# An LSTM with an RNN behind it: the weights' preparation shared out anew between two engines

## The diff under test

The warm-up grows from 40 to 84 products and waits for x alone. ScalarE takes row sums of magnitudes (an upper bound of the row's maximum) in place of VectorE's maxima for piece 1 and half of piece 3 of wx0, pieces 1 and 3 of wh0, and the whole of wx1 and wh1. The first piece of wx0 is made in two halves; the prologue's reads on ScalarE are put between the weights' parts it makes; the products with the lower part of a weight come last in each projection, and TensorE waits for upper and lower parts apart, and for wh0 by piece. The second layer's lower parts move to other places in blocks 0 and 1, and the lower parts of x for block 1 move into block 0. x of block 1 is loaded ahead of the bias and wh0. The diff is cut: semaphores, counts and GpSimd's waits are left out.

```diff
@@ -24,7 +24,7 @@
 XB = 3
 YB = 3
 DIRECT = 4
-WARM_UP = 40
+WARM_UP = 84
 Q = BT * N // 2
 KH = C // 2
 HIDDEN_SCALE = 2.0 ** 14
...
@@ -359,11 +362,12 @@
             load_x(0)
             load_weights("wx0")
+            load_x(1)
             sp.dma_start(bias[:, :], biases).then_inc(bias_loaded, 16)
             load_weights("wh0")
             def blocks(k):
-                if k.load_x:
+                if k.load_x and not k.prologue:
                     load_x(k.b + 2)
                 if k.prologue:
...
@@ -432,7 +446,29 @@
             def hi_of_weights(name, n):
                 act.wait_ge(w_scaled, NAMES.index(scale_name(name, n)) + 1)
                 nc.scalar.activation(piece(name, PARTS[name][0], n), piece(name, STAGE[name], n),
-                                     ACT.Copy, scale=scale[scale_name(name, n)]).then_inc(w_hi_ready, 1)
+                                     ACT.Copy, scale=scale[scale_name(name, n)]
+                                     ).then_inc(wh0_hi_ready if name == "wh0" else w_hi_ready, 1)
+
+            def sum_of_wh0(n):
+                act.wait_ge(w_loaded["wh0"][n], 16)
+                nc.scalar.activation(piece("wh0", wh0[1], n), piece("wh0", stage_wh0, n), ACT.Abs,
+                                     accum_out=part_max[scale_name("wh0", n)][:, 1:2]).then_inc(wh0_summed, 1)
+
+            def sum_of_wx1():
+                act.wait_ge(w_loaded["wx1"][0], 16)
+                nc.scalar.activation(wx1[1][:, :, :], stage_wx1, ACT.Abs,
+                                     accum_out=part_max["wx1"][:, :]).then_inc(wx1_summed, 1)
+
+            def sum_of_wh1():
+                act.wait_ge(w_loaded["wh1"][0], 16)
+                nc.scalar.activation(wh1[1][:, :, :], stage_wh1, ACT.Abs,
+                                     accum_out=part_max["wh1"][:, :]).then_inc(wh1_summed, 1)
+
+            def hi_of_wx0_half(half):
+                act.wait_ge(w_scaled, NAMES.index("wx0") + 1)
+                columns = slice(half * 2 * P, (half + 1) * 2 * P)
+                nc.scalar.activation(piece("wx0", wx0[0], 0)[:, :, columns], piece("wx0", stage_wx0, 0)[:, :, columns],
+                                     ACT.Copy, scale=scale["wx0"]).then_inc(w_hi_ready, 1)
             def read_lstm_chunk(k, m):
...
@@ -546,7 +582,14 @@
             last.then_inc(h0_hi_ready, 1)
             hi_of_second_rows(0)
             hi_of_first_rows(0)
-            hi_of_weights("wx0", 0)
+            act.wait_ge(w_loaded["wx0"][1], 16)
+            nc.scalar.activation(piece("wx0", wx0[1], 1), piece("wx0", stage_wx0, 1), ACT.Abs,
+                                 accum_out=part_max["wx0"][:, 1:2]).then_inc(wx0_summed, 1)
+            act.wait_ge(w_loaded["wx0"][G - 1], 16)
+            nc.scalar.activation(piece("wx0", wx0[1], G - 1)[:, KH:C, :], piece("wx0", stage_wx0, G - 1)[:, KH:C, :],
+                                 ACT.Abs, accum_out=part_max["wx0"][:, C:C + 1]).then_inc(wx0_summed, 1)
+            hi_of_wx0_half(0)
+            hi_of_wx0_half(1)
             hi_of_weights("wx0", 1)
             act.wait_ge(bias_loaded, 16)
...
@@ -635,27 +678,44 @@
                     if s > 0 and k.last:
                         read_last_products(s - 1)
-                    if k.prologue and s == 1:
-                        read_chunks(2)
-                        hi_of_weights("wx0", 2)
-                        hi_of_weights("wx0", 3)
-                    if k.prologue and s == 3:
-                        hi_of_weights("wh0", 0)
-                        read_chunks(1)
-                        hi_of_weights("wh0", 1)
-                        read_chunks(len(chunks))
-                        hi_of_weights("wh0", 2)
-                        hi_of_second_rows(1)
-                        hi_of_weights("wh0", 3)
-                        hi_of_first_rows(1)
-                    if k.first and s in (1, 2):
-
+                    read_chunks(len(chunks))
+                    if k.first and s == 0:
+                        sum_of_wh1()
+                    if k.first and s == 1:
                         for n in range(C):
-                            hi_of_weights(("wx1", "wh1")[s - 1], n)
-                            read_chunks(1)
-                    read_chunks(len(chunks))
-
-            run_blocks(blocks)
+                            hi_of_weights("wx1", n)
+                    if k.first and s == 2:
+                        for n in range(C):
+                            hi_of_weights("wh1", n)
+
+            def prologue(k):
+                def read(*chunks):
+                    for m in chunks:
+                        read_lstm_chunk(k, m)
+
+                sum_of_wh0(1)
+                read(0, 1)
+                hi_of_weights("wx0", 2)
+                read(2, 3)
+                sum_of_wh0(3)
+                read(4)
+                hi_of_weights("wx0", 3)
+                read(5, 6)
+                hi_of_weights("wh0", 0)
+                read(7, 8)
+                hi_of_weights("wh0", 1)
+                read(9, 10)
+                hi_of_weights("wh0", 2)
+                read(11, 12, 13)
+                hi_of_weights("wh0", 3)
+                read(14, 15)
+                hi_of_second_rows(1)
+                hi_of_first_rows(1)
+                sum_of_wx1()
+
+            prologue(known_block(-1))
+            for b in range(NB):
+                blocks(known_block(b))
             rnn_tanh(T - 2)
             read_last_products(BT - 1)
             rnn_tanh(T - 1)
...
@@ -684,18 +744,21 @@
             def max_of_piece(name, n):
                 dve.wait_ge(w_loaded[name][n if LOADS[name] == G else 0], 16)
+                rows = piece(name, STAGE[name], n)
+                if name == "wx0" and n == G - 1:
+                    rows = rows[:, 0:KH, :]
                 part = scale_name(name, n)
-                column = n % MAXIMA[part]
-                last = nc.vector.tensor_reduce(part_max[part][:, column:column + 1], piece(name, STAGE[name], n),
+                column = 0 if part in HALVES else n
+                last = nc.vector.tensor_reduce(part_max[part][:, column:column + 1], rows,
                                                AX_XY if LOADS[name] == G else AX_X, ALU.max,
                                                apply_absolute_value=True)
-                if column == MAXIMA[part] - 1:
+                if part in HALVES or n == C - 1:
                     last.then_inc(w_part_maxed, 1)
             def scale_of_weights(name):
                 dve.wait_ge(w_all_maxed, NAMES.index(name) + 1)
                 maxima = [all_max[name][:, i:i + 1] for i in range(MAXIMA[name])]
-                if MAXIMA[name] == C:
+                if MAXIMA[name] >= C:
                     scale_step(nc.vector.tensor_reduce(all_max_whole[:, :], all_max[name][:, :], AX_X, ALU.max))
                     maxima = [all_max_whole[:, :]]
...
@@ -839,22 +911,28 @@
                 nc.vector.scalar_tensor_tensor(z[:, :, :], products[:, :, 0, :], unscale,
                                                z[:, :, :], ALU.mult, ALU.add).then_inc(ready, 1)
-            def second_layer_piece(s, n):
-
-
-                name = ("wx1", "wh1")[s % 2]
-                if s < 2:
-                    max_of_piece(name, n)
-                else:
-                    lo_of_weights(name, n)
-
-            def second_layer_scales(s):
-
-                scale_of_weights(("wx1", "wh1")[s])
+            def second_layer_in_wait(k, s):
+
+                if k.first and s >= 2:
+                    lo_of_weights("wx1", 3 * (s - 2))
+                if k.rnn_first and s == 0:
+                    lo_of_weights("wh1", 2)
+
+            def second_layer_behind(s):
+
+                if s == 0:
+                    scale_of_weights("wx1")
                 if s == 1:
+                    scale_of_weights("wh1")
                     nc.vector.tensor_scalar(rnn_unscale_h[:, :], inv["wh1"], 1.0 / HIDDEN_SCALE, None,
                                             ALU.mult)
                     nc.vector.tensor_tensor(rnn_unscale_first[:, :], inv["wh1"], inv["h0"], ALU.mult)
+                if s == 2:
+                    for n in (1, 2):
+                        lo_of_weights("wx1", n)
+                if s == 3:
+                    for n in range(2):
+                        lo_of_weights("wh1", n)
             def scale_of_y(k):
                 nc.vector.tensor_tensor(unscale_y[:, :], inv_xy[k.b % 3][:, 1:2], inv["wx1"],
...
@@ -890,8 +968,10 @@
                 dve.wait_ge(ig_done, t + 1)
                 add_products(z_ig, ps_ig, unscales[:, 0:1], xz[k.parity][:, 0:2 * C, here],
                              z_lo_ready, 2 * t + 1, z_ig_ready)
-                if k.first:
-                    second_layer_piece(s, 0)
+                if k.first and s == 0:
+                    lo_of_second_rows(1)
+                    lo_of_first_rows(1)
+                second_layer_in_wait(k, s)
                 if k.last:
```

(110 more changed lines are left out.)

## What the kernel has to compute

```python
def lstm(x, h0, Wx, Wh, b):                  # Wx, Wh: 512 x 2048
    xz = jnp.einsum('ntd,dk->ntk', x, Wx) + b
    def step(carry, xz_t):
        prev_h, prev_c = carry
        z = xz_t + prev_h @ Wh
        ai, af, ao, ag = jnp.split(z, 4, axis=1)
        i, f, o = jax.nn.sigmoid(ai), jax.nn.sigmoid(af), jax.nn.sigmoid(ao)
        next_c = f * prev_c + i * jnp.tanh(ag)
        next_h = o * jnp.tanh(next_c)
        return (next_h, next_c), next_h
    ...                                      # scan over the steps, c0 = 0
x = x + lstm(x, cond, L0_Wx, L0_Wh, L0_b)
xw = jnp.einsum('ntd,dh->nth', x, L1_Wx) + L1_b       # L1_Wx, L1_Wh: 512 x 512
x = x + scan(lambda h, xw_t: jnp.tanh(xw_t + h @ L1_Wh), h0=cond, xw)
```

## Baseline

| what | value |
|---|---|
| median of three runs | 1699.47 us |
| profiled execution, its own time | 1699.41 us |
| its span in the trace | 1697.6 us |
| TensorE matmul busy | 1657.6 us (98%) |
| VectorE busy | 1395.8 us (82%) |
| ScalarE busy | 868.4 us (51%) |
| chain that ended last | PE 93%, DVE 4%, issue 1%, ACT 1% |

### Profiler output for the unedited kernel

One profiled execution on the slowest core, in us unless ns is written; L12 is line 12 of the kernel. 1 busy time (PEld: TensorE's weight loads), 2 busy tenths in 40 slices (PEclk: granted clock), 3 DMA queues, 4 the chain that ended last, 5 costly groups with the idle time before them and its releaser, 6 DMA issues.

```text
span 1697.6 us, 70945 instructions
## 1 busy us (share of the span) xinstructions
PE 1657.6 (98%) x32376; PEld 1628.6 (96%) x32376; DVE 1395.8 (82%) x2952; ACT 868.4 (51%) x2116; POOL 18.8 (1%) x42
## 2 busy tenths in 40 slices
PE   5899999999999999999999999999999999999997
PEld 4789999999999999999999999999999999999997
DVE  7888888888888888888888888888888888888877
ACT  4554545555545545555555545545554555554543
POOL 0000000000000000000000000000000000000000
PEclk9999999999999999999999999999999999999999
DMA  7102100000000000000000000000000000000000
GB/s 265 50 14 76 40 15 28 27 28 15 27 15 27 27 28 15 27 15 28 27 28 15 27 16 27 28 27 15 17 26 27 28 26 17 15 28 27 15 15 27
DMA packets 17693, 52.92 MB, mean 31 GB/s; under 512 B 1520, under 2 KB 2160, under 8 KB 17392
## 3 DMA queue, kind: packets, MB, share of 16 engines
q1 hardware_dynamic: 17248, 48.25, 7.9%
q10 hardware_dynamic: 144, 0.13, 0.0%
HBM read 31.60 MB, written 16.78 MB: 28 GB/s over the span
## 4 chain that ended last, share of the span: by engine, by line
PE 93%; DVE 4%; issue 1%; ACT 1%; DMA 0%; POOL 0%; DVEq 0%; POOLq 0%
PE ps_proj L1122 13%; PE ps_proj L1099 12%; PE ps_ig L1110 10%; PE ps_fo L1110 10%; PE ps_ig L1122 9%; PE ps_diff L1122 9%; PE ps_ig L1111 5%; PE ps_fo L1111 5%; PE ps_rnn L1110 5%; PE ps_ig L1114 3%; PE ps_fo L1114 3%; PE ps_rnn L1111 3%; PE ps_ig L1113 2%; PE ps_fo L1113 2%; PE ps_rnn L1114 2%
## 5 line engine op out<-in xcount | busy, mean ns | idle before, releaser
L1110 PE MATMUL ps_ig<-h_parts,wh_hi 128*128 128x128 f16 x3072 | 356.7, 220 | 5.9 <-DVE wh_lo L710 3.9
L1110 PE MATMUL ps_fo<-h_parts,wh_hi 128*128 128x128 f16 x3072 | 354.7, 220 | 0.0
L1111 PE MATMUL ps_ig<-h_parts,wh_lo 128*128 128x64 f16 x3072 | 353.0, 193 | 0.0
L1111 PE MATMUL ps_fo<-h_parts,wh_lo 128*128 128x64 f16 x3072 | 351.2, 193 | 0.0
L1110 PEld LDWEIGHTS ps_ig<-h_parts,wh_hi 128*128 128x128 f16 x3072 | 288.6, 98 | 7.3 <-issue 5.7
L1110 PEld LDWEIGHTS ps_fo<-h_parts,wh_hi 128*128 128x128 f16 x3072 | 287.7, 98 | 0.0
L1111 PEld LDWEIGHTS ps_ig<-h_parts,wh_lo 128*128 128x128 f16 x3072 | 274.6, 98 | 0.0
L1111 PEld LDWEIGHTS ps_fo<-h_parts,wh_lo 128*128 128x128 f16 x3072 | 273.7, 98 | 0.0
L584 ACT ACTIVATE z_ig<-z_ig 128x256 f32<-128x256 f32 x128 | 53.3, 417 | 414.0 <-DVE z_ig L839 414.0
L1114 PE MATMUL ps_ig<-h_parts,wh_hi 128*128 128x128 f16 x1024 | 225.9, 221 | 0.0
L1114 PE MATMUL ps_fo<-h_parts,wh_hi 128*128 128x128 f16 x1024 | 225.3, 220 | 0.0
(11 more groups left out here) (166 smaller groups left out, 5440.3 us busy)
## 6 DMA issues: line engine op xcount, KB each, us to landing
xT<-in_x SPq DMA_DIRECT2D x32, 512.0 KB, 3.5
out<-arena SPq DMA_DIRECT2D x31, 512.0 KB, 2.7
arena<-in_Wx SPq DMA_DIRECT2D x5, 1024.0 KB, 8.4
arena<-in_Wh SPq DMA_DIRECT2D x5, 1024.0 KB, 14.0
spare<-in_Wx SPq DMA_DIRECT2D x8, 512.0 KB, 5.0
out<-arena SPq DMA_DIRECT2D x4, 128.0 KB, 1.9
spare<-in_h ACTq DMA_DIRECT2D x1, 128.0 KB, 4.1
bias<-in_biases SPq DMA_DIRECT2D x1, 10.0 KB, 11.7
```

Of the source, the lines that this page charges most:

```text
L1110: nc.tensor.matmul(whole, hi, both, start=(k == 0), stop=False)
L1111: nc.tensor.matmul(first, lo, upper, start=False, stop=False)
```

## A guess before measuring

Weight preparation on VectorE and ScalarE was taken to bound the kernel up to the first dense recurrence, TensorE later. Sum: 1699.5 - 9.2 (start) - 2.0 (block 0) + 2.2 (block 1) = 1690.5 us, range 1686 to 1695.5.

## Measured

The kernel needs nearly the same time, 0.34% less.

The changed kernel takes 1693.63 us in the median of seven runs (1692.21 to 1693.97), the kernel before 1698.76 us (1698.62 to 1699.72): ratio 0.9966, interval [0.9956, 0.9975]. That is 5.1 us faster; 9 us were forecast. The profiled execution took 1693.97 us, with a span of 1691.8 us where it was 1697.6 us. The seven times lie in two groups, 1692.2 to 1692.3 us and 1693.6 to 1694.0 us, and the profiled execution is the longest of them, so that the difference of the two spans, 5.8 us, is not quite that of the medians.

What follows compares the result with a forecast made beforehand.

Steps and rivals of the forecast that it cites:

- That the preparation of the weights bounds the start, and that time won there stays won: Up to the first dense recurrence VectorE and ScalarE weight preparation binds; later TensorE is nearly always busy, keeping early gains.
- The scale of wx0 at 17.6 us and the first product at 19.5 us: Prologue: scale at 17.6 instead of 20.46 us, first product at about 19.5 instead of 25.09, 5.5 us earlier.
- ScalarE sets the pace, 28.3 us of work, to about 46: Prologue from 17.6 us: eight upper pieces, two row sums, sixteen reads; projections after the first step start 9.2 us earlier.
- The clock in the first step: First recurrence step: granted clock 0.69 before, near full if TensorE hardly pauses; part of the 9.2 us won.
- Block 0 lighter by 2 us: Block 0: the maxima leave VectorE, which was given a gain of 2 us.
- The loss of 2.2 us in block 1: Block 1's step 0: wh1's last two lower parts, 0.66 us each plus gate sums; TensorE waits, about 2.2 us lost.
- The sum: Whole kernel: 1699.5 - 9.2 - 2.0 + 2.2 = 1690.5 us.
- The fear that the row sums on ScalarE would hold sigmoids and reads until the kernel is slower, 1703 us: Row sums, wh1's included, delay ScalarE; TensorE pauses, loses its clock: 1703 us. Slower by over 0.2% had chance 0.03.

## Looking back

### Why the prediction had the direction and half of the size

The main cause of the measured gain is the prologue: with the first layer's part of the change alone the kernel took 1691.16 us, 8.0 us less than before. The second layer's part, as placed, takes 2.5 us of that back by the medians (about 1.1 us in the changed kernel's three shortest executions, 2.5 to 2.8 us in the other four), so that about 5 us remain. The cause of that loss is the place of wh1's last two lower parts: with these alone moved into block 0 the kernel took 1689.89 us, 3.7 us less than the whole change.

- **That the preparation of the weights bounds the start, and that time won there stays won:** held. TensorE's lead at the second block's step 2, 5.9 us, is the 5.8 us of the whole span.
- **The scale of wx0 at 17.6 us and the first product at 19.5 us, as VectorE has fewer maxima:** 18.4 and 19.68 us. VectorE's work was no longer the limit: the last piece of wx0 landed only at 15.6 us, and ScalarE waited 3.4 us for it and VectorE 0.4 us. The start was right, but worth nothing by itself: in the kernel with wh1's parts in block 0, the warm-up put back behind the scale made the first product come 2.7 us later, and the time was 1689.18 us against 1689.89 us.
- **ScalarE sets the pace, 28.3 us of work, to about 46; block 0's projections at 49.5, 9.2 us won:** the last read of the prologue ended at 46.01 and the projections started at 50.30, 8.25 us ahead of before. The step held, within a microsecond, but the end at 46 was partly luck, as its errors cancel: ScalarE began 0.8 us late and stood 0.9 us waiting for the last piece of wh0, and its work was 26.7 us and not 28.3 us, mostly since a read ends 0.1 us into the next instruction and so costs 0.45 us and not 0.55 us. The picture was too simple as well: the chain of waits ran through the load of wh0 to 29.1 us first (its last piece landed at 29.1 us and before at 26.4 us; x of block 1 is now loaded ahead of it), and VectorE was nearly as full (busy for 25.0 us of the 27.8 us from 19.6 to 47.4, ScalarE for 26.9 us). With the maxima of half of wh0 back on VectorE the kernel took 1695.22 us, 1.6 us more than the whole change, although ScalarE had 4.2 us less to do. Two row sums, with the earlier scale that they allow, thus account for 1.6 us of the prologue's 8.0 us. How the rest divides between wx0's row sums, the order of the work and the waits by piece was not tried.
- **The clock in the first step:** held. Before, TensorE paused 3.9 us ahead of it and the step took 8.24 us (50.47 to 58.71), at a granted clock down to 0.50; after, it came without a pause, at 1.00, and took 5.60 us (43.67 to 49.27). That is 2.6 of the 8.25 us.
- **Block 0 lighter by 2 us:** it measured 3.1 us (lead 8.25 us at its first projections, 11.3 us at block 1's first recurrence), and with the second layer's part undone these 3.1 us were gone. The cause given, maxima leaving VectorE, fits the traces: the first gate sum of step 1 began 2.5 us after its products had ended, and now 0.1 us after. It was not tried alone. ScalarE's order of parts and reads is not the cause, being the same in both kernels.
- **The loss of 2.2 us in block 1:** this is the step that failed, mis-sized by more than a factor of two. The wait that it named was right, and so was its price: TensorE waited 2.29 us for wh1's last lower part, 2.5 us of the lead. But the lead shrank by 5.5 us in all (11.3 to 5.9), as what follows the wait had been put at nothing. Behind it the granted clock fell to half and the 48 products took 7.08 in place of 5.40 us, another 1.7 us. The next step cost 1.3 us more: two late reads made TensorE wait 0.4 and 0.6 us, since VectorE now made the next block's lower parts of x ahead of that step's gate sum. With wh1's parts back in block 0 the wait and the low clock were both gone, and the kernel was 3.7 us faster by the medians. With x's lower parts back as well it took 1689.70 us: those two waits went, and one of 0.7 us came a step earlier.
- **The sum:** 9.2 and 2.0 us won and 2.2 us lost were forecast, 1690.5 us; 1693.63 us was measured, inside the range of 1686 to 1695.5. With measured terms it is -8.25 - 3.1 + 5.5, or 5.9 us less, against 5.8 us between the two spans. The fear that the row sums on ScalarE would hold sigmoids and reads until the kernel is slower, 1703 us, did not come true: one of them, that of wx1, held the first sigmoid, and that cost about 0.4 us.

The forecast named the clock as a gain at the first step and did not apply the same reading to the pause that it predicted itself. The Trainium skill, "TensorE: Matmul & The Clock Gate", section "What's actually happening", says that the array's clock is at half by default and that activity is what lifts it. The traces agree: the granted clock was 0.50 from 52 to 55 us behind the 3.9 us pause before, and 0.69 on average from 100 to 103 us behind the 2.3 us pause after.

### What to carry to other kernels

Where a pause of the dense engine is predicted, price it twice: once for the pause and once for the clock behind it, by what the trace shows at another pause of the same kernel. An engine's earlier start is worth only as much as its suppliers can follow: read which chain of waits reaches the next fixed point, and count the lead there and not at the start. When a change has two halves, follow the lead from place to place; the place where it shrinks names the half to undo.

### What had not been expected of the hardware

- **A pause of 2.3 us seems to cost the clock in some executions and not in others.** The seven runs of the changed kernel lie in two groups: 1692.21, 1692.33 and 1692.33 us with a mean granted clock of 1.000, and 1693.63 to 1693.97 us with 0.998 to 0.999. The groups are 1.3 to 1.8 us apart, the size of the 1.7 us that the profiled execution lost (it is one of the second group). Without the pause the four runs lay within 0.15 us. The kernel with half of wh0's maxima back on VectorE has the same pause of 2.29 us; its trace shows the half clock behind it too (0.50 from 100 to 103 us), and of its eight executions one took 1693.93 us and seven 1695.16 to 1695.65 us. That the groups differ in just this place is inferred, as the shorter executions were not traced.
- **The clock fell after TensorE was busy again.** The first dozen products behind the pause ran at full speed, the half clock came 1.3 us after the restart. In the kernel with half of wh0's maxima back on VectorE, pauses of 0.2, 0.8, 0.7 and 1.2 us in and behind the first step left that step and the projections behind it at full speed (granted clock 1.00 from 43.3 to 57.8 us).
- **A row sum on ScalarE cost no more than a maximum on VectorE.** On 128x2048 float32, the sum of magnitudes took 1.91 us and its read-out 0.19 us; the maximum took 2.28 us. The Trainium skill, "ScalarE: Activation LUTs", section "What ACT_TABLE_LOAD costs", gives 186 ns plus 0.833 ns an element for an activation with immediate operands, an estimate of 1.89 us here; the trace agrees with 1.91 us. The Trainium skill, "ScalarE: Activation LUTs", section "Rules for kernel authors", gives `max` to VectorE for its speed in bf16. The tensors here are float32, and by the times above the maximum on VectorE was no shorter than the sum on ScalarE. With the two row sums of wh0 turned back into maxima on VectorE the kernel was 1.6 us slower, which measures how the work is shared between the two engines and not the price of one instruction.
